# Relation sums by a plain scatter into a table and a last node pass, in a four-layer graph network

## The diff under test

`gated_nodes` stores `x3` alone. `relation_edges` writes its sums plainly into a table `rel_sum`, with the helper that the other edge phases use, which skips rows beyond the table; there are no spare rows, no row numbers made on VectorE and no order between steps. Since nodes without edges get no row, `rel_sum` is zeroed beforehand, one 256 KB DMA in each step of `attention_edges`. A new phase, `last_sum_nodes`, reads `x3` and `rel_sum`, adds them and the bias on VectorE, and stores `out`. The diff, cut to its core:

```diff
-        gated_nodes(nc, size, scratch, out, k)
-        relation_edges(nc, size, a, scratch, out, k)
+        gated_nodes(nc, size, scratch, k)
+        relation_edges(nc, size, a, scratch, k)
+        last_sum_nodes(nc, size, scratch, out, k)
...
-            for table in (scratch["sum"], out):
+            for table in (scratch["sum"],):
...
+        zero, zero_ready = ph.sb("zero", [P, ROWS]), ph.sem("zero_ready")
+        zeroed = ph.dma_sems("zeroed")
...
+                    sp.dma_start(rows_of(scratch["rel_sum"], i), zero[:, :]).then_inc(at(zeroed, u), 16)
...
+            dve.memset(zero[:, :], 0.0).then_inc(zero_ready, 1)
...
-                    dve.wait_ge(x3_ready, j + 1)
-                    if begun(j - 4):
-                        dve.wait_ge(at(base_out, u - 2), moved(j - 4, u - 2))
-                    dve.tensor_tensor(at(base, u - 2)[:, :, :], at(x3, u - 2)[:, :, :], k.rel_b_rep[:, :, :], ALU.add
-                                      ).then_inc(base_ready, 1)
...
-                    act.wait_ge(base_ready, j + 1)
-                    act.dma_start(rows_of(out[0:size.rows, :], j), flat(at(base, u - 3))
-                                  ).then_inc(at(base_out, u - 3), 16)
...
-                    pool.wait_ge(target_ready, j + 1)
+                    pool.wait_ge(at(again_in, u - 5), moved(j, u - 5))
                     pool.wait_ge(res_ready, j + 1)
-                    if begun(j - 1):
-
-                        pool.wait_ge(at(added, u - 6), moved(j - 1, u - 6, TILES))
                     pool.sem_inc(pool_turn, 1)
-                    add_rows(pool, out, at(res, u - 5), at(target, u - 5), at(added, u - 5))
+                    scatter(pool, scratch["rel_sum"], at(res, u - 5), at(again, u - 5), size.rows - 1,
+                            at(scattered, u - 5))
...
-                    dve.wait_ge(at(again_in, u - 3), moved(j, u - 3))
-                    if begun(j - 4):
-                        dve.wait_ge(at(added, u - 3), moved(j - 4, u - 3, TILES))
-                    dve.tensor_tensor(at(target, u - 3)[:, :], at(again, u - 3)[:, 0:TILES], k.dump_row[:, :],
-                                      ALU.min).then_inc(target_ready, 1)
...
+def last_sum_nodes(nc, size, scratch, out, k):
+
+
+    S = size.steps
+    with Phase(nc, "n5") as ph:
+        x3, x3_in = ph.loaded("x3", [P, TILES, D])
+        rel, rel_in = ph.loaded("rel", [P, TILES, D])
+        base, base_ready = ph.made("base", [P, TILES, D])
+        total, total_ready = ph.made("total", [P, TILES, D], 4)
+        total_out = ph.dma_sems("total_out")
+        block = ph.ctx.enter_context(nc.Block())
+
+        @block.sync
+        def _(sp):
+            def body(i, u):
+                if live(i, S):
+                    if begun(i - 4):
+                        sp.wait_ge(base_ready, i - 3)
+                    sp.dma_start(flat(at(x3, u)), rows_of(scratch["x3"], i)).then_inc(at(x3_in, u), 16)
+                    if begun(i - 4):
+                        sp.wait_ge(total_ready, i - 3)
+                    sp.dma_start(flat(at(rel, u)), rows_of(scratch["rel_sum"], i)).then_inc(at(rel_in, u), 16)
+            run_steps(sp, body, S, 0)
+
+        @block.vector
+        def _(dve):
+            def body(i, u):
+                if live(i, S):
+                    dve.wait_ge(at(x3_in, u), moved(i, u))
+                    if begun(i - 2):
+                        dve.wait_ge(total_ready, i - 1)
+                    dve.tensor_tensor(at(base, u)[:, :, :], at(x3, u)[:, :, :], k.rel_b_rep[:, :, :], ALU.add
+                                      ).then_inc(base_ready, 1)
+                j = i - 1
+                if live(j, S):
+                    dve.wait_ge(base_ready, j + 1)
+                    dve.wait_ge(at(rel_in, u - 1), moved(j, u - 1))
+                    if begun(j - 4):
+                        dve.wait_ge(at(total_out, u - 1), moved(j - 4, u - 1))
+                    dve.tensor_tensor(at(total, u - 1)[:, :, :], at(base, u - 1)[:, :, :], at(rel, u - 1)[:, :, :],
+                                      ALU.add).then_inc(total_ready, 1)
+            run_steps(dve, body, S, 1)
+
+        @block.scalar
+        def _(act):
+            def body(i, u):
+                if live(i, S):
+                    act.wait_ge(total_ready, i + 1)
+                    act.dma_start(rows_of(out[0:size.rows, :], i), flat(at(total, u))).then_inc(at(total_out, u), 16)
+            run_steps(act, body, S, 0)
+            for u in range(SLOTS):
+                act.wait_ge(total_out[u], all_moved(S, u))
...
+    scratch["rel_sum"] = table("rel_sum", (R, D))
```

More of the change, by code:

```diff
@@ L383, in _ @@
                          zero[:, :].unsqueeze(1).broadcast_to([P, S, TILES * MEAN_COLS])).then_inc(zeroed, 16)
-            for table in (scratch["sum"], out):
+            for table in (scratch["sum"],):
                 act.dma_start(table[size.rows:size.rows + ROWS, :].rearrange("(p r) d -> p (r d)", p=P),
                              zero[:, 0:ROWS]).then_inc(zeroed, 16)
-            act.wait_ge(zeroed, 3 * 16)
+            act.wait_ge(zeroed, 2 * 16)
         @block.gpsimd
@@ L914, in body @@
                     sp.dma_start(at(row, u - 3)[:, :], row_values_of(scratch, j)).then_inc(at(row_in, u - 3), 16)
+            sp.wait_ge(zero_ready, 1)
             run_steps(sp, body, S, 3)
+            for u in range(SLOTS):
+                sp.wait_ge(zeroed[u], all_moved(S, u))
         @block.gpsimd
@@ L1698, in _, with gated_nodes @@
             run_steps(pe, body, S, 3)
-def gated_nodes(nc, size, scratch, out, k):
+def gated_nodes(nc, size, scratch, k):
     S = size.steps
@@ L1711, in gated_nodes @@
         x3, x3_ready = ph.made("x3", [P, TILES, D], 4)
-        base, base_ready = ph.made("base", [P, TILES, D], 4)
-        x3_out, base_out = ph.dma_sems("x3_out"), ph.dma_sems("base_out")
+        x3_out = ph.dma_sems("x3_out")
         pool_turn = ph.sem("pool_turn")
@@ L1791, in _, with relation_edges @@
                 act.wait_ge(x3_out[u], all_moved(S, u))
-                act.wait_ge(base_out[u], all_moved(S, u))
-def relation_edges(nc, size, a, scratch, out, k):
+def relation_edges(nc, size, a, scratch, k):
     S = size.steps
@@ L1810, in relation_edges @@
         res, res_ready = ph.made("res", [P, TILES, D], 4)
-        target, target_ready = ph.made("target", [P, TILES], 4, I32)
-        added = ph.dma_sems("added")
+        scattered = ph.dma_sems("scattered")
         pool_turn = ph.sem("pool_turn")
@@ L1836, in body @@
                     if begun(j - 4):
-                        sp.wait_ge(target_ready, j - 3)
+                        sp.wait_ge(at(scattered, u - 3), moved(j - 4, u - 3, TILES))
                     sp.dma_start(at(again, u - 3)[:, :], row_values_of(scratch, j)).then_inc(at(again_in, u - 3), 16)
@@ L1851, in body @@
                 if live(j, S):
-                    pool.wait_ge(target_ready, j + 1)
+                    pool.wait_ge(at(again_in, u - 5), moved(j, u - 5))
                     pool.wait_ge(res_ready, j + 1)
-                    if begun(j - 1):
-                        pool.wait_ge(at(added, u - 6), moved(j - 1, u - 6, TILES))
                     pool.sem_inc(pool_turn, 1)
-                    add_rows(pool, out, at(res, u - 5), at(target, u - 5), at(added, u - 5))
+                    scatter(pool, scratch["rel_sum"], at(res, u - 5), at(again, u - 5), size.rows - 1,
+                            at(scattered, u - 5))
             run_steps(pool, body, S, 5)
             for u in range(SLOTS):
-                pool.wait_ge(added[u], all_moved(S, u, TILES))
+                pool.wait_ge(scattered[u], all_moved(S, u, TILES))
         @block.vector
@@ L1917, in body @@
                     if begun(j - 4):
-                        act.wait_ge(at(added, u), moved(j - 4, u, TILES))
+                        act.wait_ge(at(scattered, u), moved(j - 4, u, TILES))
                     act.activation(at(res, u)[:, :, :], at(ps_r, u)[:, :, :], ACT.Copy).then_inc(res_ready, 1)
@@ L2023 @@
     a = {n: nc.dram_tensor(n, v.shape, mybir.dt.from_np(v.dtype), kind="ExternalInput").ap() for n, v in arrays.items()}
-    out = nc.dram_tensor("out", (R + ROWS, D), F32, kind="ExternalOutput").ap()
+    out = nc.dram_tensor("out", (R, D), F32, kind="ExternalOutput").ap()
     def table(name, shape, dt=F32):
```

## What the kernel has to compute

```python
h = jnp.maximum(_layernorm(x, axis=-1), 0.0)
x = x + _L2_gnn_ref(h, edge_attr_32, edge_index, ...)   # x3 in the kernel
h = jnp.maximum(_layernorm(x, axis=-1), 0.0)
x = x + _L3_gnn_ref(h, edge_index, edge_type_8, weight, bias)

def _L3_gnn_ref(x, edge_index, edge_type, weight, bias):
    out = jnp.zeros((N, weight.shape[2]), dtype=x.dtype)
    for r in range(weight.shape[0]):            # 8 relations
        rel_mask = (edge_type == r).astype(x.dtype)
        msgs = (x @ weight[r])[src] * rel_mask[:, None]
        sums = jax.ops.segment_sum(msgs, dst, num_segments=N)
        counts = jax.ops.segment_sum(rel_mask, dst, num_segments=N)
        out = out + jnp.where(counts[:, None] > 0, sums / jnp.maximum(counts, 1.0)[:, None], 0.0)
    return out + bias
```

## Baseline

| | |
|---|---|
| median of three runs | 7278.4 us (7277.77 to 7279.04) |
| the profiled execution: its own time, its span | 7275.72 us, 7274.0 us |
| busy over the span: PE, DVE, ACT, POOL | 56%, 57%, 31%, 60% |
| phase e3, first gather to last accumulating DMA | about 6010 to 7266 us |
| phase n4, first to last store of `base` | 5530.7 to 5997.0 us |
| mean granted TensorE clock | 0.725 of full speed |
| HBM traffic | 452.69 MB read, 464.35 MB written |

### Its profile

The page is one execution under the profiler, slowest core; times in us unless marked ns, Lnnn a source line. Parts: engine busy times, 40 slices in busy tenths (PEclk is TensorE's granted clock), DMA queues, the critical chain, the costliest instruction groups (busy, mean ns, idle before and its releaser), DMA issues. The chain is left out here.

```text
span 7274.0 us, 77949 instructions
## 1 busy us (share of the span) xinstructions
PE 4108.1 (56%) x14034; PEld 2429.5 (33%) x14034; DVE 4131.5 (57%) x11066; ACT 2262.0 (31%) x4611; POOL 4365.1 (60%) x3737
## 2 busy tenths in 40 slices
PE   1566666100076676655995445777770007878876
PEld 1344334100044444433444444444440003333332
DVE  6222222466477777766444445666666996666664
ACT  0222222233233333323554443111112332222222
POOL 2666666566666667650005554666666557888887
PEclk9666666555577777765996667888885558888888
DMA  6333333577511112129445555555545652333333
GB/s 211 96 104 103 107 106 109 183 242 230 175 41 50 53 55 60 53 85 385 144 160 179 174 169 152 104 100 103 104 89 157 212 204 42 43 43 43 43 43 37
DMA packets 767165, 872.40 MB, mean 120 GB/s; under 512 B 212894, under 2 KB 425586, under 8 KB 767104
## 3 DMA queue, kind: packets, MB, share of 16 engines
q1 hardware_dynamic: 440656, 453.86, 21.0%
q0 software_dynamic: 200704, 185.92, 13.9%
q10 hardware_dynamic: 125744, 231.99, 8.7%
HBM read 452.69 MB, written 464.35 MB: 126 GB/s over the span
## 5 line engine op out<-in xcount | busy, mean ns | idle before, releaser
L544 POOL DMA_INDIRECT at_first_table<-n_h,n_first_edge x784 | 792.7, 1011 | 1056.2 <-ACT n_h L226 587.6
L552 POOL DMA_INDIRECT sum_table<-e_res,e_target x392 | 659.8, 1683 | 379.2 <-issue 115.2
L1961 PE MATMUL e_m<-e_by_rel,rel_w 128*128 128x512 f32 x1568 | 809.2, 676 | 0.0
L552 POOL DMA_INDIRECT out<-e_res,e_target x392 | 619.4, 1580 | 135.6 <-issue 110.5
L544 POOL DMA_INDIRECT att_table<-e_res,e_row x392 | 453.4, 1157 | 307.3 <-issue 244.6
L544 POOL DMA_INDIRECT mean_table<-e_res,e_row x392 | 390.6, 996 | 316.3 <-DVE e_res L648 201.4
L536 POOL DMA_INDIRECT e_x<-x,e_idx x392 | 379.7, 969 | 241.1 <-DMA e_idx<-idx 122.2
L1090 PE MATMUL e_hs<-ident,e_hs 128*128 128x128 f32 x392 | 91.3, 376 | 740.3 <-DMA e_hs<-h_table,e_idx 740.3
L1898 DVE SCALAR_TENSOR_TENSOR e_by_rel<-e_y,e_part_t 128x512 f32<-128x512 f32 x784 | 477.6, 681 | 0.0
L536 POOL DMA_INDIRECT e_hs<-h_table,e_idx x392 | 397.4, 1014 | 131.7 <-issue 119.2
L1961 PEld LDWEIGHTS e_m<-e_by_rel,rel_w 128*128 128x128 f32 x1568 | 331.3, 217 | 427.2 <-issue 427.2
(11 more groups left out here) (242 smaller groups left out, 10721.4 us busy)
## 6 DMA issues: line engine op xcount, KB each, us to landing
x_table<-n_x ACTq DMA_DIRECT2D x294, 256.0 KB
e_hd<-at_first_table SPq DMA_DIRECT2D x196, 256.0 KB
n_x<-x_table SPq DMA_DIRECT2D x196, 256.0 KB
mean_table<-prep_zero ACTq DMA_DIRECT2D x1, 25284.0 KB
n_mean<-mean_table SPq DMA_DIRECT2D x98, 258.0 KB
e_edge<-edge128T SPq DMA_DIRECT2D x98, 256.0 KB
at_first_table<-e_zero SPq DMA_DIRECT2D x98, 256.0 KB
gate_table<-e_gate ACTq DMA_DIRECT2D x98, 256.0 KB
```

The source lines that it names most:

```text
L544: pool.indirect_dma_start(out=table, out_offset=bass.IndirectOffsetOnAxis(ap=idx[:, t:t + 1], axis=0), in_=tile[:, t, :], in_offset=None, ...
L552: pool.indirect_dma_start(out=table, out_offset=bass.IndirectOffsetOnAxis(ap=idx[:, t:t + 1], axis=0), in_=tile[:, t, :], in_offset=None, ...
L1961: ins = pe.matmul(flat(at(ps_m, u - 1)), k.rel_w[:, r, :], at(by_rel, u - 1)[:, r, :], start=(r == 0), stop=(r == RELS - 1))
```

## On the chip

The kernel needs nearly the same time, 0.3% more.

The changed kernel took 7290.31 us (median of 16 runs, 7265.09 to 7313.3) against 7268.67 us before (median of 16 runs, 7251.65 to 7279.04). The ratio is 1.003, with a 95% interval of 1.0018 to 1.0041: it is 0.3% slower. The profiled execution took 7298.33 us, its span is 7296.5 us.

What follows compares the result with a forecast made beforehand. It took GpSimd to pace the relation phase, TensorE close behind, and VectorE to pace `gated_nodes`. Sum: 7278 - 195 - 140 + 205 + 8 = 7156 us; expected 7160 us, range 7080 to 7245 us.

Steps and rivals of the forecast that it cites:

- The node phase that made `x3`: In `gated_nodes`, without VectorE's addition of base, GpSimd and the ScalarE chain take over near 3.4 us a step: minus 140 us.
- The new pass: `last_sum_nodes` runs like the node pass at 3300 us, 1.92 us a step; with filling, draining and barrier plus 205 us.
- The zeroing in the attention phase: In `attention_edges` the zeroing DMAs find the DMA engines mostly idle: plus 8 us, an estimate.
- The relation phase: In `relation_edges` GpSimd paces at 12.96 us a step; shorter scatters let it fall until TensorE takes over: minus 195 us.
- The forecast's second limit: In `relation_edges` TensorE, busy 10.0 us a step, may take over from GpSimd at 10.5 us, saving 2.0 us a step.

## Review

### Why the prediction was wrong

The forecast was 7160 us, 1.6% faster; the kernel became 0.3% slower. Point by point:

- **The node phase that made `x3`: right in size, not in what paces it.** The forecast was that VectorE's addition of the bias (1.673 us of a step of 4.8 us) goes, that GpSimd and ScalarE take over, and that about 3.4 us a step remain, 140 us less. Measured: 482.0 to 326.0 us, 3.33 us a step, 156 us less. But VectorE stayed the busiest, with 182.6 of 200 us against 153.0 of GpSimd and 112.3 of ScalarE. GpSimd's addition, which had run against VectorE's, fell from 1672 to 1264 ns. The Trainium skill, page "SBUF — State Buffer", section "SBUF: two separate sides", says that a VectorE instruction with two inputs in SBUF and a GpSimd instruction that reads SBUF take turns at one pair of ports, and that the one that comes second stands still until the other's whole instruction is done. This case agrees with it: VectorE's instruction on 128x4 elements with two inputs takes 1035 ns in this phase beside GpSimd's additions, and 0.16 us in the relation phase, where GpSimd adds nothing.
- **The new pass: right.** Read from a node pass with the same two loads and a store a step, it was put at 205 us. It took 197.0 us behind 7.7 us of barrier, at 395 GB/s.
- **The zeroing in the attention phase: right that it is small.** Forecast plus 8 us, measured 1282.2 to 1273.2 us, and 1258.8 to 1306.3 us in other kernels with the same zeroing: no effect that can be told.
- **The relation phase: wrong, and this is the step that failed.** The forecast added up GpSimd's instructions, 4 x 1.27 + 4 x 1.30 = 10.3 us a step, took TensorE as the next limit at 10.5 us, and so took 195 us off the phase. It had no term for a wait of GpSimd on the results of the other engines. The scatter did fall from 1580 to 995 ns. The phase went from 1267.3 to 1255.0 us, 12 us less. GpSimd now pauses for about 5 us in every second step: the idle time before its scatters grew from 135.6 to 358.2 us, and the freed time came back as a wait.

**The main cause, shown.** In the relation phase the results of TensorE reach ScalarE and VectorE late when GpSimd issues its eight indirect DMAs of a step at 1.3 us each: in 28 of 56 steps, with a median of 6.6 us, 182 us in a stretch of 700 us. GpSimd then waits for ScalarE's copy of the sums. In the same phase of the kernel before, with accumulating DMAs of 1.58 us, this never happened in 57 steps, nor did it in 55 steps of the changed kernel with its scatters made accumulating. With a fill of 0.555 us on GpSimd after each plain scatter the late results were gone and the phase fell to 1186.7 us, the kernel to 7233.67 us, though GpSimd had more to do. It is the denser issue that costs, and the pause cancels what the shorter DMA gives. With only 12 us from the relation phase, the 156 us of the node phase and 9 us of the attention phase, which are no more than it varies by, the 205 us of the new pass and its barrier are not paid for: the span grew by 22.5 us.

**Ruled out as the cause.** TensorE's throughput: half of the relation matmuls left out took off 62 us, and a wait that let TensorE stand still for 7.57 us left the phase at 1254.9 us. VectorE: half of the masks left out took off 18 us. The rows that the bound skips: with none skipped the phase took 1265.3 us, with nearly all skipped 1264.4 us, and half of the steps were late in both. The kind of write by itself: the plain scatter is prompt when it is spaced. What did shorten the phase was fewer DMAs: two scatters left out of four gave 982.0 us. The forecast's second limit, 10.5 us a step for TensorE, was read from its busy time and was never reached: with two scatters less a step of 9.9 us held all its work. The Trainium skill, page "Trainium Kernel Development and Optimization", section "Performance Expectations", calls matmul busy time a bad measure of how close a kernel is to its limit. This case agrees: the same matmuls made TensorE busy for 10.2 us a step in the changed kernel (161.5 us in 15.9 steps, granted clock 0.84) and for 9.3 us with two scatters less (188.6 us in 20.3 steps, granted clock 0.94).

**Left open.** Why dense DMAs of GpSimd hold back TensorE's results was not found. In 25 of the 28 late steps the copy begins 2.37 to 2.47 us after GpSimd's last DMA of a run has ended on its engine, and 1.05 to 1.33 us after the last packet of GpSimd's DMA queue. That fits with a signal that is held until those DMAs are through, but no run changed their landing by itself. The kernels with prompt signals also walk in a rhythm of one step and the late ones in one of two, and which of the two brings the other wasn't separated. With GpSimd's scatters one step later the phase took 1258.4 us: the gathers then waited for their indices, and SyncE's loads of these for a late signal of TensorE (6.64 us in one step); it says nothing on more slack. The kernel with the fills, the one with the accumulating scatter, the one with nearly all rows skipped and those with half the work ran once each.

**What the page before already held.** The mean and the attention edge phases of the kernel before use the same mix, four gathers and four plain scatters of 1.0 to 1.16 us a step. They took 1210.3 and 1282.2 us, 12.4 and 13.1 us a step, not 10.3. The forecast took the duration of one scatter from there and not the step. The lag itself was there to be seen too, in the mean phase of the kernel before:

```profile
353.01 0.66 PE L733 MATMUL e_t<-ident,e_h 128*128 128x128 f32 x4 [3.42 <-issue]
...
358.56 0.95 POOL L536 DMA_INDIRECT e_x<-x,e_idx  x1 [0.30 <-issue]
...
361.98 0.60 ACT L686 ACTIVATE e_ht<-e_t 128x512 f32<-128x512 f32 x1 [9.03 <-remote]
...
363.76 1.02 POOL L544 DMA_INDIRECT mean_table<-e_res,e_row  x1 [4.25 <-DVE e_res L648]
```

The transposes end at 353.67, ScalarE copies them out at 361.98, 2.47 us after GpSimd's run of DMAs has ended, and GpSimd pauses. Such a lag of over 1 us is in 39 of 81 steps between 300 and 1300 us, with a median of 7.2 us. How much of that phase's step it makes was not tested.

### What to carry to other kernels

When an instruction is swapped for a shorter one, look for a phase that already runs the new mix and take its time per step; the sum of busy times is only a lower bound. After a change that gives nothing back, compare idle time before the changed instruction: where "issue" grows by what the instruction lost, look in the timeline for an engine that starts long after what it waits for had ended. A separate pass over all rows is cheap to forecast and dear to pay (205 us here), so it needs a saving that a run has shown.

### What was not expected of the hardware

- TensorE's results reached ScalarE with a median lag of 6.6 us, where there was one, while GpSimd issued plain indirect DMAs every 1.3 us: in 28 of 56 steps of the changed kernel, in 27 of 55 with all rows in range, in 19 of 56 with TensorE idle behind the transposes, in 39 of 81 steps of the mean phase of the kernel before, in none of 57, 55 and 58 steps of the relation phase where each scatter or accumulating DMA had about 1.85 us. ScalarE's and VectorE's own signals were never late, and ScalarE, VectorE's scan behind it and SyncE's loads all waited on TensorE's.
- 0.555 us more work on GpSimd after each scatter made the phase 68 us shorter and the granted clock of TensorE over the phase was 0.88 in place of 0.83.
- In the relation phase an accumulating indirect DMA costs GpSimd 1.58 us against 1.00 us for the plain one, with and without skipped rows.
- Skipping rows by the bound gave no time back: 1255.0, 1265.3 and 1264.4 us with part, none and nearly all of the rows skipped, the last two on another chip.
